# Rest keys compared tap by tap, with shorter position arithmetic and a new order of pieces

**Profiler page.** One profiled execution on the slowest core, in us unless ns is written; L12 is line 12 of the kernel. 1 busy time (PEld: TensorE's weight loads), 2 busy tenths in 40 slices (PEclk: granted clock), 3 DMA queues, 4 the chain that ended last, 5 costly groups with the idle time before them and its releaser, 6 DMA issues.

```text
span 135.1 us, 3237 instructions; the slowest of 8 cores (127.9 to 135.1 us)
## 1 busy us (share of the span) xinstructions
PE 104.1 (77%) x1217; PEld 82.9 (61%) x1222; DVE 91.8 (68%) x292; ACT 59.6 (44%) x156; POOL 32.2 (24%) x52
## 2 busy tenths in 40 slices
PE   6789473999769979989999999831994409995760
PEld 2285241877347868879999988721593409992340
DVE  4727976077882338668979865768975099977941
ACT  3129983872205477386776764510223231142010
POOL 6487032800001041909712000050300000001021
PEclk9999959599965899999999999965579755799997
DMA  4989999800000000000000004999389950000000
GB/s 88 168 199 338 325 300 278 218 0 0 5 0 0 7 0 0 0 5 0 0 7 0 0 17 70 150 289 338 137 178 228 349 228 2 5 0 0 5 19 19
DMA packets 10386, 13.42 MB, mean 99 GB/s; under 512 B 889, under 2 KB 7553, under 8 KB 10370
## 3 DMA queue, kind: packets, MB, share of 16 engines
q1 hardware_dynamic: 9954, 13.01, 36.1%
q10 hardware_dynamic: 416, 0.20, 0.5%
HBM read 12.99 MB, written 0.21 MB: 98 GB/s over the span
## 4 chain that ended last, share of the span: by engine, by line
PE 53%; DVE 28%; issue 8%; ACT 5%; DMA 2%; POOL 1%; POOLq 0%; DVEq 0%; ACTq 0%
PE DOWN L848 9%; PE UP L838 8%; PE RING L884 4%; DVE OHM L1229 3%; PE RING L887 3%; DVE nmax L1125 2%; PE SUM L738 2%; PE RING L771 2%; DMA cst<-in_consts 2%; PE RING L776 2%; PE RING L774 2%; PE MISC L636 2%; PE RING L753 2%; DVE KM L1026 2%; PE MISC L631 2%
## 5 line engine op out<-in xcount | busy, mean ns | idle before, releaser
L550 ACT ACTIVATE hT<-UP,M 128x128 f32<-128x128 f32 x72 | 20.2, 377 | 6.5 <-PE UP L838 6.5
L848 PE MATMUL DOWN<-W,hT 128*128 128x128 f32 x144 | 19.2, 280 | 0.3 <-ACT hT L550 0.3
L848 PEld LDWEIGHTS DOWN<-W,hT 128*128 128x128 f32 x144 | 17.4, 192 | 0.8 <-ACT hT L550 0.5
L884 PE MATMUL RING<-TAB,OHM 128*128 128x32 f16 x320 | 10.0, 181 | 7.3 <-DVE OHM L1229 4.5
L838 PE MATMUL UP<-xnTf,W 128*128 128x128 f16 x216 | 14.6, 219 | 0.3 <-ACT hT L550 0.3
L884 PEld LDWEIGHTS RING<-TAB,OHM 128*128 128x128 f16 x320 | 9.3, 99 | 8.9 <-DVE OHM L1229 5.7
L838 PEld LDWEIGHTS UP<-xnTf,W 128*128 128x128 f16 x216 | 13.1, 98 | 1.0 <-issue 0.6
L642 PE MATMUL UP<-idle_rows 128*128 128x512 bf16 x32 | 10.6, 466 | 2.9 <-DVE sc L1252 1.4
L360 POOL TENSOR_TENSOR rstd<-ve,mhalf 128x1 f32<-128x1 f32 x8 | 4.4, 554 | 27.5 <-DVE ve L933 27.3
L1239 DVE TENSOR_TENSOR prod<-RING,Qx 128x256 f32<-128x256 f32 x10 | 4.2, 422 | 6.7 <-ACT GV L585 5.8
L509 ACT ACTIVATE PT<-RING 128x512 f32<-128x512 f32 x10 | 6.0, 597 | 5.3 <-PE RING L776 2.7
(11 more groups left out here) (276 smaller groups left out, 231.7 us busy)
## 6 DMA issues: line engine op xcount, KB each, us to landing
OHM<-scratch_positions SPq DMA_DIRECT2D x10, 512.0 KB, 9.9
w1f<-in_w SPq DMA_DIRECT2D x3, 768.0 KB, 9.9
W<-in_w SPq DMA_DIRECT2D x3, 768.0 KB, 15.1
OHR<-scratch_positions SPq DMA_DIRECT2D x8, 160.0 KB, 7.5
M<-in_mats SPq DMA_DIRECT2D x1, 591.5 KB, 13.6
W<-in_w SPq DMA_DIRECT2D x1, 512.0 KB
keys_in<-in_keys SPq DMA_DIRECT2D x1, 145.0 KB, 3.8
X<-in_x ACTq DMA_DIRECT2D x1, 128.0 KB, 3.4
```

The lines of the kernel that those rows point to most:

```text
L550: last = act.activation(hT[:, i % HSLOTS, chunk], UP[:, i % 2, chunk], ACT.Silu, scale=1.0 / W1SCALE, bias=b1c[:, piece[2] * NC + c:piece[ ...
L848: last = pe.matmul(o, hT[:, i % HSLOTS, c * T:(c + 1) * T], W2[:, e, c, :], start=(c == 0), stop=(c == NC - 1))
L884: pe.matmul(o[:, h], OHM[:, b, n, h], TAB[:, 0, part, h, :], start=((h, part) == (0, 0)), stop=False)
```

**Starting point.**

| what | before |
|---|---|
| time, median of 3 runs (lowest to highest) | 135.63 us (134.79 to 136.09) |
| profiled execution, its own time | 136.85 us |
| its span on the slowest core (fastest core) | 135.1 us (127.9 us) |
| TensorE matmul busy | 104.1 us, 77% of the span |
| VectorE busy | 91.8 us, 68% |
| ScalarE busy | 59.6 us, 44% |
| GpSimd busy | 32.2 us, 24% |
| chain that ended last: TensorE / VectorE / issue | 53% / 28% / 8% |
| position rows of taps: 10 transfers | 512 KB each, 9.9 us to landing |
| rest rows: 8 transfers | 160 KB each, 7.5 us to landing |

**Computes.**

```python
sign_lens = (1 - mask).sum(-1).astype(jnp.float32) - 1.0
loc_x = jnp.mod(ref + off + loc, sign_lens[:, None, None, None])
xg = loc_x / (key_len - 1) * 2.0 - 1.0
ix = ((xg + 1.0) * key_len - 1.0) / 2.0
x0 = jnp.floor(ix)
dx = ix - x0
i0 = x0.astype(jnp.int32); i1 = i0 + 1
w0 = (1.0 - dx)[..., None]; w1 = dx[..., None]
sk = 0.5 * (w0 * _gather_pad0(Kh, i0) + w1 * _gather_pad0(Kh, i1))
sv = 0.5 * (w0 * _gather_pad0(Vh, i0) + w1 * _gather_pad0(Vh, i1))
scores = jnp.einsum('bhqd,bhqkd->bhqk', Qh / math.sqrt(HD), sk)
attn = jax.nn.softmax(scores, axis=-1)
ctx = jnp.einsum('bhqk,bhqkd->bhqd', attn, sv)
```

**Patch.**

- One tile OH holds both kinds of position rows by tap (16 rows of the first keys, 4 of the rest), and one comparison a tap makes the one-hot matrix of both. The rest rows get a constant (C_SHIFT) added in the position arithmetic, so that they are compared with the same column. Piece Ot is gone.
- The rest rows come in two transfers for each group of heads (taps 0 and 1 behind tap 0's rows, taps 2 to 4 behind tap 2's) in place of one.
- The position arithmetic is shorter: the sign is taken into Woff2 and offb (moved from L to Y), the wrap rounds to the nearest multiple and adds a length where the rest is negative.
- The list of pieces has a new order.

```diff
+REST = (slice(0, 2), slice(2, NK))
+REST_WHEN = (0, 2)
...
-    D.1.3 F0e.1 G0d.0 U.1.7 T.0 R.1.3 D.1.4 T.1 D.1.5 U.1.8 Rb.1 D.1.6-8 R.1.4-8 F2.1 G0b.0 G0s.1 G0a.1 G0c.1 G0d.1
-    Ot.0 O.0.2 O.0.0 Z.3 G0b.1 O.0.1 Z.4 G1.0.0-2 O.0.4 Pk.0.0 O.0.3 G1.0.3 Pk.0.1 G1.0.4 Pk.0.2-4 G2a.0 O.1.0 Ot.1
-    G2b.0 G1.1.0 O.1.1-2 G2c.0 G1.1.1 G3a.0 Pk.1.0 O.1.3 G1.1.2 Pk.1.1 O.1.4 G1.1.3 Pk.1.2 G1.1.4 Pk.1.3-4 G2a.1
...
+    U.1.3 G0a.0 U.1.4 F0h.1 G0c.0 D.1.2 F0d.1 D.1.3 F0e.1 G0d.0 U.1.5 T.0 U.1.6 R.1.0-3 U.1.7 T.1 D.1.4 U.1.8 Rb.1
+    D.1.5-8 R.1.4-7 G0b.0 R.1.8 F2.1 G0a.1 G0s.1 G0c.1 O.0.0 G0d.1 O.0.1-3 Z.2 G1.0.0 G0b.1 G1.0.1-2 Pk.0.0 O.0.4
+    G1.0.3-4 Pk.0.1-4 G2a.0 O.1.0 G2b.0 G2c.0 G1.1.0 O.1.1 G3a.0 O.1.2 G1.1.1 O.1.3 G1.1.2-3 Pk.1.0 O.1.4 G1.1.4
...
-                        if n == 0:
+                        for c, taps in enumerate(REST):
+                            if n != REST_WHEN[c]:
+                                continue
                             for j in range(NQ):
-                                sp.dma_start(JBR[32 * j:32 * j + 32, b].rearrange("p q n s -> p (q n s)"),
-                                             dj[b, 1, j * UNQ:(j + 1) * UNQ].rearrange("x s -> (x s)")
-                                             .partition_broadcast(32)).then_inc(jbr_in[b], 16)
+                                own = dj[b, 1].rearrange("(j n q) s -> j n (q s)", j=NQ, n=NK)[j, taps]
+                                sp.dma_start(JB[32 * j:32 * j + 32, b, taps, H:].rearrange("p n q s -> p n (q s)"),
+                                             own.partition_broadcast(32)).then_inc(jbr_in[b][c], 16)
...
-                    pe.wait_ge(oht_ready, b + 1)
...
-                    step(dve.tensor_scalar(rstds[:, b], rstd[:, b], sgn[:], None, ALU.mult))
                     dve.wait_ge(misc_ready, m + 1)
-                    step(dve.scalar_tensor_tensor(out=p[0], in0=MISC[:, 0:HN], scalar=rstds[:, b], in1=offb[:, b],
+                    step(dve.scalar_tensor_tensor(out=p[0], in0=MISC[:, 0:HN], scalar=rstd[:, b], in1=offb[:, b],
                                                   op0=ALU.mult, op1=ALU.add))
                     dve.nop().then_inc(misc_free, 1)
-                    step(dve.tensor_scalar(p[1], p[0], per, -0.5, ALU.mult, ALU.add))
-                    step(dve.tensor_scalar(p[1], p[1], MAGIC, -MAGIC, ALU.add, ALU.add))
-                    step(dve.scalar_tensor_tensor(out=p[2], in0=p[1], scalar=less, in1=p[0], op0=ALU.mult, op1=ALU.add))
-                    step(dve.scalar_tensor_tensor(out=p[1], in0=p[2], scalar=size, in1=p[1], op0=ALU.is_ge, op1=ALU.add))
-                    step(dve.scalar_tensor_tensor(out=p[1], in0=p[2], scalar=0.0, in1=p[1], op0=ALU.is_lt, op1=ALU.subtract))
-                    step(dve.scalar_tensor_tensor(out=p[0], in0=p[1], scalar=size, in1=p[0], op0=ALU.mult, op1=ALU.add))
-                    step(dve.tensor_scalar(p[2], p[0], back, -0.5, ALU.mult, ALU.add))
-                    step(dve.tensor_scalar(p[3], p[2], -0.5, MAGIC, ALU.add, ALU.add))
+                    step(dve.tensor_scalar(p[1], p[0], per, MAGIC, ALU.mult, ALU.add))
+                    step(dve.tensor_scalar(p[1], p[1], -MAGIC, less, ALU.add, ALU.mult))
+                    step(dve.tensor_tensor(p[0], p[1], p[0], ALU.add))
+                    step(dve.tensor_scalar(p[1], p[0], 0.0, wrap, ALU.is_lt, ALU.mult))
+                    step(dve.scalar_tensor_tensor(out=p[2], in0=p[0], scalar=back, in1=p[1], op0=ALU.mult, op1=ALU.add))
+                    step(dve.tensor_scalar(p[3], p[2], -1.0, MAGIC, ALU.add, ALU.add))
...
-                elif kind == "Ot":
-
-                    dve.wait_ge(jbr_in[b], 16 * NQ)
-                    dve.tensor_scalar(OHR[:, b], JBR[:, b], cst[:, C_KR:C_KR + 1], None, ALU.is_equal).then_inc(oht_ready, 1)
                 elif kind == "O":
...
                     dve.wait_ge(jb_in[b][n], 16)
-                    dve.tensor_scalar(OHM[:, b, n], JBM[:, b, n], cst[:, C_K0:C_K0 + 1], None, ALU.is_equal).then_inc(oh_ready, 1)
+                    dve.wait_ge(jbr_in[b][0 if n < 2 else 1], 16 * NQ)
+                    dve.tensor_scalar(OH[:, b, n], JB[:, b, n], cst[:, C_K0:C_K0 + 1], None, ALU.is_equal).then_inc(oh_ready, 1)
```

More of the change, by code:

```diff
@@ L39 @@
 WARM = 10
+REST = (slice(0, 2), slice(2, NK))
+REST_WHEN = (0, 2)
 POOL_SPLITS = (5, 8)
-C_ID, C_K0, C_KR, C_LOC, C_REF, C_RANK, C_TAIL, C_VALID, C_SQ, C_SK, C_SEL, C_FIRST, C_KM, C_BQK, C_N = (
-    0, 128, 129, 130, 132, 212, 220, 221, 222, 223, 224, 240, 241, 243, 251)
+C_ID, C_K0, C_LOC, C_REF, C_RANK, C_TAIL, C_VALID, C_SQ, C_SK, C_SEL, C_FIRST, C_KM, C_BQK, C_SHIFT, C_N = (
+    0, 128, 130, 132, 212, 220, 221, 222, 223, 224, 240, 241, 243, 251, 331)
 M_WO, M_WKV, M_WQT, M_WOT, M_WQ1, M_OFF, M_WR1, M_BQ1, M_BO1, M_WV, M_B1, M_BR1, M_WR2, M_B2, M_N = (
@@ L53 @@
 ORDER = """
[L54 to L59, removed]
-    D.1.3 F0e.1 G0d.0 U.1.7 T.0 R.1.3 D.1.4 T.1 D.1.5 U.1.8 Rb.1 D.1.6-8 R.1.4-8 F2.1 G0b.0 G0s.1 G0a.1 G0c.1 G0d.1
-    Ot.0 O.0.2 O.0.0 Z.3 G0b.1 O.0.1 Z.4 G1.0.0-2 O.0.4 Pk.0.0 O.0.3 G1.0.3 Pk.0.1 G1.0.4 Pk.0.2-4 G2a.0 O.1.0 Ot.1
-    G2b.0 G1.1.0 O.1.1-2 G2c.0 G1.1.1 G3a.0 Pk.1.0 O.1.3 G1.1.2 Pk.1.1 O.1.4 G1.1.3 Pk.1.2 G1.1.4 Pk.1.3-4 G2a.1
-    G3b.0 G2b.1 G2c.1 G3s.0 G3c.0 G3a.1 G3d.0 G3b.1 G3s.1 G3c.1 G3d.1
+    A0s.0-1 Qx.0 A0a.0 A0b.0 Kx.0 K.0-1 Rw.0 A1.0.0 Sh.0-1 A1.0.1 Sh.2 A1.0.2-5 A0a.1 A2.0 W0.0 Sl.6 V.0 Sl.2 A3.0.4
+    Sl.4 A3.0.0 Sl.0 A0b.1 Yw.0 A3.0.1-2 B.0 Sl.3 A3.0.3 A1.1.0 A4.0 Sl.1 A1.1.1-4 A4t.0 A1.1.5 Z.0 P.0 Z.1 A5a.0
+    A2.1 A5b.0 A3.1.4 Sl.5 A3.1.0-1 F0s.0 F0a.0 A3.1.2 F0b.0 A3.1.3 A4.1 F0c.0 A4t.1 U.0.0-1 A5a.1 U.0.2 D.0.0 F0g.0
+    A5b.1 U.0.3-4 F0h.0 D.0.1-2 F0s.1 F0d.0 D.0.3 F0e.0 Sl.8 Sl.7 F0a.1 R.0.0 U.0.5 F0b.1 U.0.6 L.0 D.0.4 F0c.1
+    U.0.7-8 R.0.1-3 Y.0 D.0.5 U.1.0 D.0.6-8 N.0 Rb.0 R.0.4-5 U.1.1 D.1.0 U.1.2 R.0.6-8 F0g.1 F2.0 D.1.1 Nb.0 G0s.0
+    U.1.3 G0a.0 U.1.4 F0h.1 G0c.0 D.1.2 F0d.1 D.1.3 F0e.1 G0d.0 U.1.5 T.0 U.1.6 R.1.0-3 U.1.7 T.1 D.1.4 U.1.8 Rb.1
+    D.1.5-8 R.1.4-7 G0b.0 R.1.8 F2.1 G0a.1 G0s.1 G0c.1 O.0.0 G0d.1 O.0.1-3 Z.2 G1.0.0 G0b.1 G1.0.1-2 Pk.0.0 O.0.4
+    G1.0.3-4 Pk.0.1-4 G2a.0 O.1.0 G2b.0 G2c.0 G1.1.0 O.1.1 G3a.0 O.1.2 G1.1.1 O.1.3 G1.1.2-3 Pk.1.0 O.1.4 G1.1.4
+    Pk.1.1-4 G2a.1 G3b.0 G2b.1 G2c.1 G3s.0 G3c.0 G3a.1 G3d.0 G3b.1 G3s.1 G3c.1 G3d.1
 """
@@ L138, in build @@
         tg = sb("tg", [128, 4])
-        lens = sb("lens", [128, 4])
+        lens = sb("lens", [128, 5])
         sgn = sb("sgn", [128, 1])
@@ L168, in build @@
         rstd = sb("rstd", [128, NB, 1])
-        rstds = sb("rstds", [128, NB, 1])
         mhalf = sb("mhalf", [128, 1])
@@ L194, in build @@
         jT = sb("jT", [HN, 2, T], BF16)
-        OHM = sb("OHM", [128, NB, NK, H, T], F16)
-        OHR = sb("OHR", [128, NB, NQ, NK, T], F16)
-        JBM, JBR = OHM[:].bitcast(BF16), OHR[:].bitcast(BF16)
+        OH = sb("OH", [128, NB, NK, H + NQ, T], F16)
+        JB = OH[:].bitcast(BF16)
         prod = sb("prod", [128, 2, H * 2, DK])
@@ L255, in build @@
          xh_ready, xl_ready, ex_out, z_router, d_ready, odds_ready, w9_ready, up_ready, h_ready, down_ready, down_free, pos_ready,
-         jT_ready, j_out, oh_ready, oht_ready, g_ready, gv_ready, gk_used, z_ready, e_ready, cx_ready, cx1_ready, gw_ready, x_done, stored) = (
+         jT_ready, j_out, oh_ready, g_ready, gv_ready, gk_used, z_ready, e_ready, cx_ready, cx1_ready, gw_ready, x_done, stored) = (
             sem(n) for n in (
@@ L261, in build @@
                 "xh_ready xl_ready ex_out z_router d_ready odds_ready w9_ready up_ready h_ready down_ready down_free pos_ready "
-                "jT_ready j_out oh_ready oht_ready g_ready gv_ready gk_used z_ready e_ready cx_ready cx1_ready gw_ready x_done stored").split())
+                "jT_ready j_out oh_ready g_ready gv_ready gk_used z_ready e_ready cx_ready cx1_ready gw_ready x_done stored").split())
         w1_ready = [sem(f"w1_ready_{e}") for e in range(NE)]
         jb_in = [[sem(f"jb_in_{b}_{n}") for n in range(NK)] for b in range(NB)]
-        jbr_in = [sem(f"jbr_in_{b}") for b in range(NB)]
+        jbr_in = [[sem(f"jbr_in_{b}_{c}") for c in range(len(REST))] for b in range(NB)]
         def table(chunk, part):
@@ L327, in _ @@
                     for n in range(NK):
-                        sp.dma_start(JBM[:, b, n].rearrange("p h s -> p (h s)"), dj[b, 0, n * H:(n + 1) * H].rearrange("h s -> (h s)")
+                        sp.dma_start(JB[:, b, n, 0:H].rearrange("p h s -> p (h s)"), dj[b, 0, n * H:(n + 1) * H].rearrange("h s -> (h s)")
                                      .partition_broadcast(128)).then_inc(jb_in[b][n], 16)
-                        if n == 0:
+                        for c, taps in enumerate(REST):
+                            if n != REST_WHEN[c]:
+                                continue
                             for j in range(NQ):
-                                sp.dma_start(JBR[32 * j:32 * j + 32, b].rearrange("p q n s -> p (q n s)"),
```

(39 more changed lines are left out.)

**Forecast.** The prediction took VectorE to bound the stretch from the second block's last residual sum to its attention. Arithmetic 0.9 us plus comparison 0.9 us gave 1.8 us saved; it predicted 133.8 us, range 131.6 to 136.2.

**After the run.** The kernel now needs 3.1% less time.

| what | before | after |
|---|---|---|
| time, median of 4 runs (lowest to highest) | 135.77 us (134.79 to 136.09) | 131.21 us (130.74 to 132.45) |
| ratio, with its 95% interval | | 0.969 (0.9606 to 0.9773) |
| profiled execution, its own time | 136.85 us | 130.74 us |
| its span on the slowest core (fastest core) | 135.1 us (127.9 us) | 128.8 us (126.9 us) |
| TensorE matmul / VectorE busy | 104.1 / 91.8 us | 100.4 / 88.0 us |

What follows compares the result with a forecast made beforehand.

Steps and rivals of the forecast that it cites:

- VectorE bounds the stretch ahead of the first gather: Between the second block's last residual sum and its attention VectorE runs without a gap, so work taken from it saves time.
- The arithmetic is worth 0.9 us: Second block's position arithmetic loses scaled root, one length comparison and one wrap step: 0.75 us busy, about 0.9 with gaps.
- The fused comparison is worth 0.9 us, with two idle products still ahead of the gather: First gather needs one 0.89 us comparison instead of three in 2.30 us; TensorE's idle products limit the saving to 0.9 us.
- No gain in the second block's taps: Comparison time in sum stays, 5 of 0.89 us for 0.89 plus 5 of 0.74 us, so nothing is gained there.
- The rest rows in smaller pieces stay hidden: The rest rows travel in smaller pieces, and these transfers were expected to stay hidden; no size given.
- The new order of the expert stage is put at zero: Reordered pieces of the expert stage were counted as 0 us; a starved expert product there would make it slower.
- TensorE stands 2.51 us again inside the fifth gather: TensorE's 2.51 us stand inside the fifth gather, with no wait shown, was expected to occur again.

**Why the prediction was right or wrong.**

The main cause of the measured gain: the change took 2.07 us between the second block's sum and its first gather (8.01 to 5.94 us in the mean of the cores), where 1.8 us were forecast, and it removed a stand of TensorE inside the fifth gather, 1.70 us in the mean and up to 2.95 us, which the prediction expected to stay. The kernel before with nothing but 38 small products set into waits of TensorE, so that its program is cut at another place, lost that stand too and took 134.20 us where the kernel before took 135.62 us.

A further part lies in the slowest core, which alone sets the time. In the four executions of the kernel after it was 1.46 us over the mean of the cores, in seven of the kernel before 2.92 us. With the stand alone removed it was still 2.65 us over, so the stand explains little of that part.

Point by point:

- *VectorE bounds the stretch ahead of the first gather*: right as far as the positions, and only half right behind them. From the turning of the positions to the gather TensorE has a row of its own (two pairs of idle products and a query product, 2.73 us), which ended together with VectorE's comparisons: the one that the gather needed ended at 96.69 us, the gather started at 96.78 us. With the new code in the old order this row was still 2.73 us on every core.
- *The arithmetic is worth 0.9 us*: right. From its first step to the turning of the positions by TensorE it took 3.25 us (90.80 to 94.05), with the scaled root 3.57 us, and takes 2.65 us (88.39 to 91.04), both on the slowest core; in the mean of the cores 0.76 us of it arrived (sum to turning, 5.28 to 4.52 us).
- *The fused comparison is worth 0.9 us, with two idle products still ahead of the gather*: near in size, by luck. The row from the turning to the gather fell by 1.31 us (2.73 to 1.42). With the new code and the old order it fell by nothing; with the old code and the new order, which takes one idle pair and the query product out of it, by 0.70 us (to 2.03, with 0.53 us of waiting for VectorE). So the comparison is worth 0.61 us, and only where the order has cleared TensorE's row.
- *No gain in the second block's taps*: right, and something was lost. From the second block's first gather to the end it takes 24.74 us, 23.66 before.
- *The rest rows in smaller pieces stay hidden*: only thanks to the order. With the new code in the old order VectorE waited 2.33 us in the mean for the rows of tap 2, ahead of the first block's weighted sum, and the kernel took 137.31 us, slower than before by 0.8%. The new order sets those comparisons behind the weighted sum.
- *The new order of the expert stage is put at zero*, and the order has no other term: the second term that failed. The order has the 0.70 us above, and in the stages ahead two effects against each other, 0.49 us net in the mean. The attention ahead of it ends earlier (first expert product at 44.75 to 45.00 us in the five executions with the new order, at 46.32 to 46.71 us in the four of the old code with the old one), and the expert stage itself takes 0.83 us longer (40.58 for 39.75 us). For the slowest core the first effect is larger: the last of the eight cores began its first expert product at 48.52 to 50.19 us in the six profiled executions with the old order, and at 46.06 to 46.67 us in the five with the new one. What in the order does this was not taken apart. (In the kernel before, from 30 to 46 us, the slowest core was granted 0.79 of the TensorE clock and the fastest 1.00; in the kernel after the slowest was granted 0.89. Whether the clock is the cause is not shown.)
- *TensorE stands 2.51 us again inside the fifth gather*: wrong, and the step that failed. The stand had been read as a thing that belongs to the place. It is a race. TensorE's program comes in 16 KB packets; in the kernel after, the one in question starts 1.80 to 2.61 us after the first gather does, as the second begins (2.21 us), so about three gathers ahead of the fifth. In the kernel before its transfer started 3.57 to 6.24 us after the issue of the second block's position rows (with the DMA engines 98.3% busy on the slowest core), and the stand ended 1.40 to 1.63 us after its end on every core. After the change the first gather starts 1.24 to 1.41 us ahead of that issue instead of with it, the packet's transfer starts 0.56 to 1.30 us after the issue, with the engines 30.6% busy with data (slowest core), and nothing stands. The lead comes from the shorter row between positions and gather: the rows' issue follows the turning of the positions by 2.66 to 2.84 us in both kernels, the gather by 2.73 us before and 1.42 us after. So the same 1.31 us won twice.

The Trainium skill has the mechanism: "Runtime: NRT & Kernel Launch", section "Instruction fetch mechanics", says that each engine's sequencer fetches its program by DMA in blocks of 16 KiB (256 instructions), the next while the present one runs, and that a crossing is mostly hidden. The trace agrees with the size (10 packets, 0.16 MB) and not with the hiding: 0.47 to 2.95 us of stand, on all eight cores, while the DMA engines carried other data.

Code and order are no sum of parts. The new code in the old order made the kernel 0.8% slower, the old code in the new order 0.6% faster (interval 0.0 to 1.3%), both together 3.1% faster. The code brings the first gather 0.73 us nearer to the sum and the order 0.70; together it is 2.07. The code without the order pays its gain back in waits for rows, and the order without the code leaves the stand on two cores (2.41 and 2.61 us).

What stays open: why the last core reaches its first expert product about 2 us sooner with the new order, which no run separates. That an earlier request is what saved the kernel after rests on three things: on the kernel before, where moving the program alone removed the stand; on a run of the new code in the old order with its lengths misplaced, where the packet came late on the five cores whose first gather led the rows' issue by 0.08 to 0.58 us and in time on the three where it led by 0.60 to 1.10 us; and on the times of the packets. In the kernel after itself two idle products more ahead of the second gather did not move the packet, so there the stand was not brought back.

**What to carry to other kernels.**

A stand without a releaser that falls on the same product on every core, but differs in length by core, is worth a look at the instruction queue's packets: where one ends just ahead of the resumption, the program may have come late behind data, and what moves the program or the transfers against each other can be worth as much as an edit of the work (here 1.4 us of 4.6). Where one change makes transfers land later and another moves their first use back, price them together: here one alone was slower than before. Where a wait on one engine ends together with work on another, shortening one of them alone gives nothing: here the fused comparison needed the shorter row of TensorE. And a gain on the path is to be followed to the next transfer that it starts, since it also changes what that transfer collides with.

**What the runs showed of the hardware.**

- A TensorE instruction that only counts up a semaphore is not cheap: 80 of them made the first gather 5.56 us later, although they stood in waits of 1.64 and 3.36 us. The 38 small products (76 instructions) took 0.45 us for 12 and 0.85 us for 26 and were hidden.
- The order of the program's packets against data is settled in about a microsecond. With the first gather 0.11 us ahead to 0.06 us behind the issue of the rows the packet came late on all eight cores of the kernel before; with the new code in the old order (lengths misplaced) it came late up to a lead of 0.58 us and promptly from 0.60 us on; with the old code in the new order leads of 0.62 to 0.80 us gave starts from 1.69 to 5.61 us after the issue; in the kernel after, with a lead of 1.24 us or more, it came promptly on all cores.
